# Products of ones in TensorE's waits ahead of the first pass of an attention-and-feed-forward kernel

## The chip, the core and the metric

The kernel runs on one core of one Trainium2 chip. The engines of a core are TensorE (PE; its weight loads are listed apart as PEld), VectorE (DVE), ScalarE (ACT), GpSimd (POOL) and SyncE (SP, which issues nearly all transfers). Each runs its own list of instructions in order and meets the others through counting semaphores. The metric is the device time of one execution in microseconds.

## The reference

`x` is (16, 256, 512), `ctx` the same. The first half is a WKV recurrence along the 256 tokens of each sequence, with the layer-normed `x` as keys and `ctx` as values; the second is a feed-forward layer with weights of four bits and a low-rank addition:

```python
x = x + wkv(time_decay, time_first, layernorm(x), ctx)
h = relu(n @ w_up + b_up + n @ a_up @ b_up_lora)        # n = layernorm(x), 512 -> 2048
x = x + h @ w_down + b_down + h @ a_dn @ b_dn_lora      # 2048 -> 512
# w_up, w_down: (q - 7.5) * scale, one scale per 64 inputs
```

## The kernel before, in words

The work goes over pairs of sequences (512 tokens each), channels on the partitions. The first pair is cut in two halves of 256 tokens, FIRST and SECOND; each half, and then each pair, is a pass of 16 steps (`up` then `down`), three matmuls for each product, since each operand is split in a high and a low part (`n_hi`, `n_lo`, `up_hi`, `up_lo`, `h_hi`, `h_lo`, `dn_hi`, `dn_lo`). Everything is ordered by hand: each engine's list is written out, and a wait blocks what stands behind it on that engine.

Before the first `up` of FIRST, PE has only small work, all of it waiting on others:

- `turn_e(FIRST, c)` (L1517) transposes the exponentials of the keys, two 128x128 blocks for each of four channel groups `c`. ACT scales the result (L782), DVE multiplies it with the values (L1104) and scans (L1090). Between, ACT makes a first guess of the inverse denominator (L803, L805) and DVE refines it (`refine_half` L1166, `refine_rest` L1173), makes the numerator (L1189), and so on for the next `c`.
- `weights(n)` (L1497, L1506 or L1510) transposes a block of four-bit weights and adds the low-rank product; ACT takes the high part (`weight_hi`, L741 or L744), DVE the low part (`weight_lo`, L1056 or L1059).
- `turn_x1_first(c)` (L1532) transposes the sum of `x` and the attention back to tokens; DVE takes its statistics (L1201, L1205), POOL turns them into a scale and a shift (L583 to L588), ACT and DVE normalise one token tile each (L810, L1209).
- `turn_n` (L1540) transposes the normed tokens again; ACT takes the high part (L816), DVE the low part (L1215), for four channel groups in turn, and `up` (L1555, L1557, L1558) begins.

`ones` is a 128x128 tile that ACT writes once, near the start (L864); before the change only `mean` and `variance` read it, from the second pass on. `acc[0]` and `y1[0]` are banks of PSUM that PE writes anew later.

Of the kernel before, what the change touches and what calls it, by code (L numbers as in the profile page):

```python
# [11 lines left out]
P = 128  # L12
# [78 lines left out]
def is_down(n):  # L91

    return n % 4 >= 2


def unit(n):

    return n // 4 * 2 + n % 2
# [20 lines left out]
def up_part(i):  # L119

    return slice(i % 2 * (KT // 2), (i % 2 + 1) * (KT // 2)), slice(i // 2 * 2 * P, (i // 2 + 1) * 2 * P)
# [20 lines left out]
def build(nc, x, x_t, ctx_t, params, q_up, q_dn, w_scales, b_up, b_dn, lora_rows, lora_cols, scratch, out):  # L142
# [8 lines left out]
    with ExitStack() as ctx:  # L151
        def sb(name, shape, dt=F32):
            return ctx.enter_context(nc.sbuf_tensor(name, shape, dt))

        def psum(name):
            return ctx.enter_context(nc.psum_tensor(name, [P, 512], F32))

        def sem(name):
            return ctx.enter_context(nc.semaphore(name))
# [29 lines left out]
        ones = sb("ones", [P, P], F32R)  # L189
# [57 lines left out]
        y1 = [psum("y1_0"), psum("y1_1")]  # L247
        acc = [psum(f"acc{t}") for t in range(KT)]

        def raw_of(n):  # L250
            r = RAW_SLOTS[unit(n)]
            if r == 2:
                return up_hi_place[:, 1 if is_down(n) else 0, HID - D:]
            return (wq_dn if is_down(n) else wq_up)[:, r, :]
# [52 lines left out]
        ones_done = sem("ones_done")  # L307
# [1177 lines left out]
        def _(pe):  # L1485
            def weights(n):


                i, bank = unit(n), weight_bank[n]
                raw = raw_of(n)  # L1490
                pe.wait_ge(scaled, n + 1)
                if n >= EARLY:
                    pe.wait_ge(wlo_done, n - 1)
                for k in range(KT):

                    a = k if is_down(n) else k % 2 * 2 + k // 2
                    nc.tensor.matmul(bank[:, k * P:(k + 1) * P], raw[:, a * P:(a + 1) * P], ident[:],  # L1497
                                     start=(k == 0), stop=False, is_transpose=True, skip_group_check=True)
                q = i // (HT // CUTS)
                pe.wait_ge(*((cols_done, q) if q else (cols_first, 1)))  # L1500
                if not is_down(n):
                    ks, _ = up_part(i)
                    a = i // 2 % 2 * 2 * P
                    for k in (ks.start, ks.start + 1):
                        part = slice(k % 2 * 2 * P, (k % 2 + 1) * 2 * P)
                        last = nc.tensor.matmul(bank[:, part], rows[:, 0, k * P:(k + 1) * P], cols[:, q, a:a + 2 * P],  # L1506
                                                start=False, stop=(k % 2 == 1), skip_group_check=True)
                else:
                    col = cols[:, q, (i % (HT // CUTS)) * P:(i % (HT // CUTS) + 1) * P]
                    last = nc.tensor.matmul(bank[:], col, rows[:, 1, :], start=False, stop=True,  # L1510
                                            skip_group_check=True)
                last.then_inc(wt_done, 1)

            def turn_e(js, c):

                for j in js:
                    last = nc.tensor.transpose(turn[c % 2][:, j * P:(j + 1) * P], mix[:, j, c * P:(c + 1) * P],  # L1517
                                               ident[:])
                last.then_inc(et_done, 1)
# [8 lines left out]
            def turn_x1_first(c):  # L1528

                pe.wait_ge(res_done, c + 1)  # L1530
                for j in FIRST:
                    last = nc.tensor.transpose(acc[j][:, c * P:(c + 1) * P], x_even[:, c, j * P:(j + 1) * P], ident[:])  # L1532
                    if c == KT - 1:
                        last.then_inc(yt_done, 1)

            def turn_n(u, js, k, bank):
                if k == 0:
                    pe.wait_ge(n_done, tokens(u, js) + len(js))
                for j in js:
                    last = nc.tensor.transpose(bank[:, j * P:(j + 1) * P], xin[:, j, k * P:(k + 1) * P], ident[:])  # L1540
                last.then_inc(nt_done, 1)

            def up(u, js, i):


                cols = columns(js)
                if js != FIRST or i >= 2:
                    pe.wait_ge(relu_done, HT * u + i - 1)
                if js == FIRST:
                    pe.wait_ge(wlo_done, i // 2 * 4 + 2)  # L1550
                cut = slice(i * P, (i + 1) * P)
                for k in range(KT):
                    if i == 0:
                        pe.wait_ge(nlo_done, KT * u + k + 1)
                    nc.tensor.matmul(y1[i % 2][:, cols], up_hi[:, k, cut], n_hi[:, k, cols], start=(k == 0),  # L1555
                                     stop=False)
                    nc.tensor.matmul(y1[i % 2][:, cols], up_hi[:, k, cut], n_lo[:, k, cols], start=False, stop=False)  # L1557
                    last = nc.tensor.matmul(y1[i % 2][:, cols], up_lo[:, k, cut], n_hi[:, k, cols], start=False,  # L1558
                                            stop=(k == KT - 1))
                last.then_inc(up_done, 1)  # L1560

            def down(u, js, i):
                pe.wait_ge(hlo_done, HT * u + i + 1)
                if js == FIRST:
                    pe.wait_ge(wlo_done, i // 2 * 4 + i % 2 + 3)
                hi, lo = h_hi[slot(js, i)][:, h_columns(js, i)], h_lo[slot(js, i)][:, h_columns(js, i)]
                for t in range(KT):
                    if i == 0 and js == ALL:
                        pe.wait_ge(out_done, KT * (u - 1) + t + 1)
                    cut, bank = slice(t * P, (t + 1) * P), acc_of(js, t)  # L1570

                    begins = i == 0 and (js == ALL or t % 2 == 0)
                    nc.tensor.matmul(bank, dn_hi[:, i, cut], hi, start=begins, stop=False, skip_group_check=js != ALL)  # L1573
                    nc.tensor.matmul(bank, dn_lo[:, i, cut], hi, start=False, stop=False, skip_group_check=js != ALL)  # L1574
                    last = nc.tensor.matmul(bank, dn_hi[:, i, cut], lo, start=False, stop=(i == HT - 1),  # L1575
                                            skip_group_check=js != ALL)
                    if i == HT - 1 and t < KT - 1:
                        last.then_inc(acc_done, 1)
                last.then_inc(down_done, 1)

            def mean(u):
                pe.wait_ge(slo_done, 2 * (u - 2) + 1)
                nc.tensor.matmul(turn[0][:], ones[:], sum_hi[:], start=True, stop=False)
                nc.tensor.matmul(turn[0][:], ones[:], sum_lo[:], start=False, stop=True).then_inc(mean_done, 1)

            def variance(u):
                pe.wait_ge(slo_done, 2 * (u - 2) + 2)
                nc.tensor.matmul(turn[1][:], ones[:], sum_hi[:], start=True, stop=False)
                nc.tensor.matmul(turn[1][:], ones[:], sum_lo[:], start=False, stop=True).then_inc(vari_done, 1)


            pe.wait_ge(id_done, 1)
            pe.wait_ge(e_done, len(FIRST))
            turn_e(FIRST, 0)
            turn_e(FIRST, 1)
            pe.wait_ge(ref_done, 2)
            turn_e(FIRST, 2)
            pe.wait_ge(rows_done, 2)
            weights(0)
            pe.wait_ge(ref_done, 4)  # L1600
            turn_e(FIRST, 3)
            turn_x1_first(0)
            weights(1)
            turn_x1_first(1)
            weights(2)
            turn_x1_first(2)
            turn_x1_first(3)
            pe.wait_ge(e_done, JT)
            pe.wait_ge(ref_done, 2 * KT)
# [2 lines left out]
            pe.wait_ge(pasta_done, 3 * KT)  # L1612
            weights(3)
            pe.wait_ge(wlo_done, 1)
            for k in range(KT):
                if k == KT - 1:
                    pe.wait_ge(wlo_done, 2)
                turn_n(0, FIRST, k, n_bank[k])


            for i in range(HT):
                n = EARLY + 2 * i
# [22 lines left out]
            for i in range(HT):  # L1645
                up(1, SECOND, i)
                if i < 2:
                    down(0, FIRST, HT - 2 + i)
                else:
                    down(1, SECOND, i - 2)  # L1650
                if i == 10:
                    pe.wait_ge(ones_done, 1)
                    mean(2)
                if i == 13:
                    variance(2)
# [63 lines left out]
```

## Time and profile before

| | |
|---|---|
| three executions | 789.21, 790.62, 790.85 us; median 790.62 us |
| the profiled execution | 788.97 us, of which the profile's span is 787.1 us |
| PE busy | 761.2 us, 97% of the span |
| DVE, ACT, POOL busy | 541.9, 333.8, 319.2 us |

The span runs from the first to the last instruction; 1.9 us of the profiled execution lie around it. A busy share is a mean over the whole span, in which the first 35 us are a small part. The times of an instruction are its start and its duration; matmuls overlap, so the pitch of a run of equal matmuls (start to start) says how fast PE works, and the duration of one says how long its result takes.

### The profile page before, as it was taken

To read this page: it belongs to the slowest core of one execution; us is meant where nothing else is said; L and a number is where in the kernel's file an instruction comes from. 1 tells how busy PE (TensorE), PEld (TensorE's weight loads), DVE (VectorE), ACT (ScalarE), POOL (GpSimd) and SP (SyncE) were. 2 spreads that over 40 slices of the span, in tenths; PEclk is the share of its full clock that TensorE was granted. 3 is DMA by queue.
4 is the path that set the end of the run, shared out by engine and by line. 5 is a ranking of instruction groups with operands and counts; after the bars stand their busy time and mean duration, and the time that the engine had idled before them with its cause. 6 is when DMAs were issued, how large, how long until landed. Compare 5 with 4: busy or idle time off the path is not lost.

```text
span 787.1 us, 10870 instructions
## 1 busy us (share of the span) xinstructions
PE 761.2 (97%) x3708; PEld 633.2 (80%) x3708; DVE 541.9 (69%) x740; ACT 333.8 (42%) x591; POOL 319.2 (41%) x289
## 2 busy tenths in 40 slices
PE   2799999999999999999999999999999999999998
PEld 2698999988888888888888888888888888888886
DVE  7898899699847995588855997479936998420001
ACT  5786854444344324343344433343243433422221
POOL 6597555274322642154421733245411642212121
PEclk9999999999999999999999999999999999999999
DMA  8455410242005300143005220053004200010001
GB/s 262 146 180 177 129 61 1 78 150 96 0 1 187 94 13 1 53 134 107 0 0 166 74 53 0 3 184 107 0 0 125 88 0 0 0 54 0 1 1 54
DMA packets 34462, 54.68 MB, mean 69 GB/s; under 512 B 7968, under 2 KB 10016, under 8 KB 34432
## 3 DMA queue, kind: packets, MB, share of 16 engines
q1 hardware_dynamic: 34288, 54.32, 22.0%
q8 instruction: 14, 0.23, 0.1%
q14 instruction: 16, 0.13, 0.1%
q10 hardware_dynamic: 144, 0.00, 0.0%
HBM read 45.89 MB, written 8.42 MB: 69 GB/s over the span
## 4 chain that ended last, share of the span: by engine, by line
PE 86%; DVE 8%; ACT 2%; issue 2%; DMA 1%; POOL 0%; DVEq 0%; ACTq 0%; POOLq 0%
PE y L1558 14%; PE acc L1575 14%; PE acc L1574 14%; PE acc L1573 14%; PE y L1557 14%; PE y L1555 14%; DVE past L1090 2%; DVE st L1079 1%; PE acc L1497 1%; DVE den L1173 1%; DVE den L1166 1%; DMA wq_dn<-in_q_dn 0%; DVE dn_lo L1059 0%; DVE kv L1104 0%; DVE den L1125 0%
## 5 line engine op out<-in xcount | busy, mean ns | idle before, releaser
L622 POOL TENSOR_TENSOR h_lo<-relu,h_hi 128x512 fp32r<-128x512 f32 (+1 forms) x137 | 176.5, 1289 | 367.5 <-ACT relu L858 344.3
L852 ACT ACTIVATE h_hi<-y,bias_up 128x512 fp32r<-128x512 f32 (+1 forms) x144 | 92.1, 639 | 318.9 <-PE y L1558 317.2
L1558 PE MATMUL y<-n_hi,up_lo 128*128 128x512 f32 (+1 forms) x576 | 215.0, 373 | 0.0
L1575 PE MATMUL acc<-h_lo,dn_hi 128*128 128x512 f32 (+1 forms) x576 | 213.3, 370 | 0.0
L1557 PE MATMUL y<-n_lo,up_hi 128*128 128x512 f32 (+1 forms) x576 | 213.2, 370 | 0.0
L1573 PE MATMUL acc<-h_hi,dn_hi 128*128 128x512 f32 (+1 forms) x576 | 212.3, 369 | 0.7 <-POOL h_lo L622 0.7
L1574 PE MATMUL acc<-h_hi,dn_lo 128*128 128x512 f32 (+1 forms) x576 | 212.6, 369 | 0.0
L1555 PE MATMUL y<-n_hi,up_hi 128*128 128x512 f32 (+1 forms) x576 | 212.6, 369 | 0.0
L1557 PEld LDWEIGHTS y<-n_lo,up_hi 128*128 128x128 f32 x576 | 108.7, 189 | 21.8
L1573 PEld LDWEIGHTS acc<-h_hi,dn_hi 128*128 128x128 f32 x576 | 108.3, 188 | 21.1 <-POOL h_lo L622 0.9
L1574 PEld LDWEIGHTS acc<-h_hi,dn_lo 128*128 128x128 f32 x576 | 108.3, 188 | 21.0
L1555 PEld LDWEIGHTS y<-n_hi,up_hi 128*128 128x128 f32 x576 | 108.8, 189 | 20.2
L1558 PEld LDWEIGHTS y<-n_hi,up_lo 128*128 128x128 f32 x576 | 108.5, 188 | 19.6
L1575 PEld LDWEIGHTS acc<-h_lo,dn_hi 128*128 128x128 f32 x576 | 108.2, 188 | 19.4
L858 ACT ACTIVATE relu<-y,bias_up 128x512 f32<-128x512 f32 (+1 forms) x144 | 91.3, 634 | 0.0
L1136 DVE RECIPROCAL den<-den 128x512 f32<-128x512 f32 x24 | 80.5, 3353 | 0.8
L1345 DVE SCALAR_TENSOR_TENSOR x_odd<-acc,bias_dn,x_odd 128x512 f32<-128x512 f32 x16 | 11.4, 751 | 86.1 <-PE acc L1575 86.1
L594 POOL TENSOR_TENSOR mix<-mix,den 128x512 f32<-128x512 f32 x28 | 44.3, 1581 | 57.3 <-DVE mix L1186 57.3
L1090 DVE TENSOR_TENSOR_SCAN past<-omega,ea 128x255 f32<-128x255 f32 x56 | 49.8, 929 | 0.0
L1090 DVE TENSOR_TENSOR_SCAN past<-omega,kva 128x255 f32<-128x255 f32 x60 | 45.8, 801 | 0.3
L1278 DVE SCALAR_TENSOR_TENSOR past<-turn,past 128x512 f32<-128x512 f32 x7 | 4.8, 692 | 48.8 <-ACT past L838 48.8
L791 ACT ACTIVATE kva<-kv,alpha 128x512 f32<-128x512 f32 (+1 forms) x32 | 22.2, 695 | 34.2 <-DVE kv L1104 33.8
(158 smaller groups left out, 732.3 us busy)
## 6 DMA issues: line engine op xcount, KB each, us to landing
vin<-in_ctx_t SPq DMA_DIRECT2D x28, 256.0 KB, 4.8
mix<-in_x_t SPq DMA_DIRECT2D x24, 256.0 KB, 3.3
x_odd<-in_x_t SPq DMA_DIRECT2D x16, 256.0 KB, 3.4
out<-x_even SPq DMA_DIRECT2D x16, 256.0 KB, 5.4
out<-x_odd SPq DMA_DIRECT2D x16, 256.0 KB, 5.6
wq_up<-in_q_up SPq DMA_DIRECT2D x12, 256.0 KB, 3.5
wq_dn<-in_q_dn SPq DMA_DIRECT2D x12, 256.0 KB, 3.7
bc<-scratch SPq DMA_DIRECT2D x6, 512.0 KB, 4.4
```

The source lines that it names most:

```text
L594: nc.gpsimd.tensor_tensor(mix[:, c, :], mix[:, c, :], den[:], ALU.mult).then_inc(wkv_done, 1)
L622: nc.gpsimd.tensor_tensor(h_lo[s][:, part], relu[:, relu_columns(js, i)], h_hi[s][:, part].bitcast(F32), ALU.subtract).then_inc(hlo_done, 1)
L852: nc.scalar.activation(h_hi[s][:, part], y1[i % 2][:, cols], ACT.Relu, bias=bias_up[:, i:i + 1]).then_inc(hhi_done, 1)
L858: nc.scalar.activation(relu[:, rpart], y1[i % 2][:, cols], ACT.Relu, bias=bias_up[:, i:i + 1]).then_inc(relu_done, 1)
L1090: nc.vector.tensor_tensor_scan(state[:, a + 1:a + SEQ], omega[:, c:c + 1].broadcast_to([P, SEQ - 1]), step[:, a:a + SEQ - 1], 0.0, ALU.mul ...
L1136: nc.vector.reciprocal(den[:], den[:]).then_inc(rec_done, 1)
L1555: nc.tensor.matmul(y1[i % 2][:, cols], up_hi[:, k, cut], n_hi[:, k, cols], start=(k == 0), stop=False)
L1557: nc.tensor.matmul(y1[i % 2][:, cols], up_hi[:, k, cut], n_lo[:, k, cols], start=False, stop=False)
L1558: last = nc.tensor.matmul(y1[i % 2][:, cols], up_lo[:, k, cut], n_hi[:, k, cols], start=False, stop=(k == KT - 1))
L1573: nc.tensor.matmul(bank, dn_hi[:, i, cut], hi, start=begins, stop=False, skip_group_check=js != ALL)
L1574: nc.tensor.matmul(bank, dn_lo[:, i, cut], hi, start=False, stop=False, skip_group_check=js != ALL)
L1575: last = nc.tensor.matmul(bank, dn_hi[:, i, cut], lo, start=False, stop=(i == HT - 1), skip_group_check=js != ALL)
```

## The change

A function `busy` multiplies `ones` with `ones` into a bank whose contents are not needed, `times` times over. Seven calls of it are put between PE's steps ahead of the first `up`. The places are columns of `acc[0]` that `turn_x1_first` has not written yet, and at last `y1[0]`, which `turn_n` writes anew. PE now waits for `ones` at the very start and no longer at `mean(2)`. No other engine's list changes.

```diff
+            def busy(times, place):
+                n = place.shape[1]
+                of = ones[:, None, :].broadcast_to([P, n // P, P])
+                for _ in range(times):
+                    nc.tensor.matmul(place.rearrange("p (a b) -> p a b", b=P), ones[:], of, start=True, stop=True,
+                                     skip_group_check=True)
+            pe.wait_ge(ones_done, 1)
+            busy(14, acc[0][:])
             pe.wait_ge(id_done, 1)
             pe.wait_ge(e_done, len(FIRST))
             turn_e(FIRST, 0)
             turn_e(FIRST, 1)
+            busy(9, acc[0][:])
             pe.wait_ge(ref_done, 2)
             turn_e(FIRST, 2)
             pe.wait_ge(rows_done, 2)
             weights(0)
+            busy(5, acc[0][:])
             pe.wait_ge(ref_done, 4)
             turn_e(FIRST, 3)
             turn_x1_first(0)
             weights(1)
+            busy(10, acc[0][:, 2 * P:4 * P])
             turn_x1_first(1)
             weights(2)
+            busy(10, acc[0][:, 2 * P:4 * P])
             turn_x1_first(2)
+            busy(12, acc[0][:, 3 * P:4 * P])
             turn_x1_first(3)
...
             weights(3)
             pe.wait_ge(wlo_done, 1)
+            busy(10, y1[0][:])
             for k in range(KT):
...
                 if i == 10:
-                    pe.wait_ge(ones_done, 1)
                     mean(2)
```

On PE, from the start of the program to the first block of weights (`mix` holds the exponentials, `turn` the transposed ones, `wq_up` the raw weights; L1597 is the new matmul):

```order
 L1484 UNCONDITIONAL_BRANCH
-L1517 MATMUL turn<-ident,mix 128x128 x6
+L1597 MATMUL acc<-ones 128x512 x14
+L1517 MATMUL turn<-ident,mix 128x128 x4
+L1597 MATMUL acc<-ones 128x512 x9
+L1517 MATMUL turn<-ident,mix 128x128 x2
 L1497 MATMUL y_0<-ident,wq_up 128x128 x4
 L1506 MATMUL y_0<-dn_lo,rows 128x256 x2
+L1597 MATMUL acc<-ones 128x512 x5
```

The transposes of `c` 0 and 1 now stand behind fourteen products of 512 columns, that of `c` 2 behind nine more, and five follow the first block of weights.

On PE, from the third block of weights to the transposes of the normed tokens (`x_even` holds the sum of `x` and the attention, `x_odd` the normed tokens):

```order
+L1597 MATMUL acc<-ones 128x256 x10
+L1532 MATMUL acc<-ident,x_even 128x128 x2
+L1597 MATMUL acc<-ones 128x128 x12
+L1532 MATMUL acc<-ident,x_even 128x128 x2
 L1517 MATMUL turn<-ident,mix 128x128 x4
 L1497 MATMUL acc<-ident,wq_dn 128x128 x4
 L1510 MATMUL acc<-rows,dn_lo 128x512
+L1597 MATMUL y_0<-ones 128x512 x10
 L1540 MATMUL y_0<-ident,x_odd 128x128 x2
```

The last two `turn_x1_first` have twelve products of 128 columns between them, and `turn_n` stands behind ten of 512 columns.

## Rows read from the trace of the kernel before

**Rows 1.** The page: the clock granted to TensorE in 40 slices, tenths of full speed.

```profile
PEclk9999999999999999999999999999999999999999
```

**Rows 2.** Stages (us; busy us of each engine, instructions; granted clock, DMA share, GB/s).

```profile
15.00:20.00 5.00, 3.41 (x15) 2.82 (x13) 4.77 (x14) 3.68 (x10) 4.03 (x6) 1.00 0.53 148
...
135.00:780.00 645.00, 644.53 (x2831) 522.61 (x2832) 421.65 (x515) 241.82 (x395) 233.92 (x180) 1.00 0.17 54
...
200.00:400.00 200.00, 200.00 (x861) 161.19 (x860) 149.76 (x184) 78.76 (x128) 76.36 (x59) 1.00 0.18 58
```

**Rows 3.** PE in order of time (start, duration, us), ahead of the first pass.

```profile
8.82 1.08 PE L1517 MATMUL turn<-ident,mix 128*128 128x128 f32 x4 [8.82 <-ACT mix L752]
14.05 0.69 PE L1517 MATMUL turn<-ident,mix 128*128 128x128 f32 x2 [4.14 <-DVE den L1173]
...
15.24 0.78 PE L1506 MATMUL y<-dn_lo,rows 96*128 96x256 f32 x2
17.41 0.69 PE L1517 MATMUL turn<-ident,mix 128*128 128x128 f32 x2 [1.39 <-DVE den L1173]
...
19.03 0.77 PE L1506 MATMUL y<-dn_lo,rows 96*128 96x256 f32 x2
20.35 0.69 PE L1532 MATMUL acc<-ident,x_even 128*128 128x128 f32 x2 [0.55 <-POOL x_even L605]
...
22.83 0.69 PE L1532 MATMUL acc<-ident,x_even 128*128 128x128 f32 x2 [0.52 <-POOL x_even L605]
25.09 0.69 PE L1532 MATMUL acc<-ident,x_even 128*128 128x128 f32 x2 [1.57 <-DVE x_even L1159]
...
27.14 0.78 PE L1510 MATMUL acc<-rows,dn_lo 96*128 96x512 f32 x1
```

**Rows 4.** PE in order of time, at and after the start of the first pass.

```profile
29.88 0.66 PE L1540 MATMUL y<-ident,x_odd 128*128 128x128 f32 x2 [1.96 <-ACT x_odd L810]
...
32.34 0.41 PE L1555 MATMUL y<-n_hi,up_hi 128*128 128x256 f32 x1
32.55 0.41 PE L1557 MATMUL y<-n_lo,up_hi 128*128 128x256 f32 x1
...
33.85 0.60 PE L1497 MATMUL acc<-ident,up_hi_place 128*128 128x128 f32 x4
...
35.21 0.28 PE L1555 MATMUL y<-n_hi,up_hi 128*128 128x256 f32 x1
35.33 0.28 PE L1557 MATMUL y<-n_lo,up_hi 128*128 128x256 f32 x1
...
41.65 0.38 PE L1517 MATMUL turn<-ident,mix 128*128 128x128 f32 x2
```

**Rows 5.** ACT in order of time.

```profile
2.47 0.31 ACT L864 ACTIVATE ones<-relu 128x128 fp32r<-128x128 f32 x1
...
28.96 0.77 ACT L810 ACTIVATE x_odd<-acc,shift,rstd 128x512 f32<-128x512 f32 x1
30.58 0.38 ACT L816 ACTIVATE n_hi<-y 128x256 fp32r<-128x256 f32 x1 [0.84 <-PE y L1540]
```

**Rows 6.** DVE in order of time.

```profile
10.07 0.42 DVE L1104 TENSOR_TENSOR kv<-turn,vin 128x256 f32<-128x256 f32 x1 [0.54 <-ACT turn L782]
...
15.96 0.42 DVE L1166 TENSOR_TENSOR den<-den,turn 128x256 f32<-128x256 f32 x1
...
19.32 0.42 DVE L1166 TENSOR_TENSOR den<-den,turn 128x256 f32<-128x256 f32 x1 [0.20 <-ACT turn L805]
...
28.86 0.81 DVE L1209 TENSOR_SCALAR x_odd<-acc,rstd,shift 128x512 f32<-128x512 f32 x1 [0.99 <-POOL shift L588]
...
32.61 1.28 DVE L1059 TENSOR_TENSOR dn_lo<-acc,dn_hi 128x512 fp32r<-128x512 f32 x2
```

**Rows 7.** The chain that ended last (start, us, engine, tile, line), behind the first `up`.

```profile
33.21 0.68 DVE dn_lo L1059
...
34.26 0.51 ACT kva L791
```

## The prediction

> **What bounds the kernel.** I read the stages first. From 135 to 780 us PE is busy 644.53 of 645 us [rows 2]: there PE's own work is the time, and nothing that the change touches is in it. What the change can move is when that stretch begins, so the question is what the first 35 us are worth and how much of it reaches 135 us.
>
> Then PE in order of time. The granted clock reads full speed in every slice [rows 1], so it doesn't tell the early stretch from the rest; the pitch of equal products does. At 32.34 and 32.55 us two products of 256 columns follow each other in 0.21 us (256 columns at 1.2 GHz are 0.213), at 35.21 and 35.33 us in 0.12 us, which is the 2.4 GHz level with little lost [rows 4]. So PE works at the lower level until about 33 us, and it rises after PE has been busy without a break since 29.88 us. Two transposes take 0.69 us ahead of that (0.66 at 29.88 us) and 0.38 us at 41.65 us [rows 3, 4]: 0.31 us less for each pair at the higher level. Four transposes end in 1.08 against 0.60 us, which makes the pitch of 128 columns (1.08 - 0.69) / 2 = 0.20 us low and (0.60 - 0.38) / 2 = 0.11 us high.
>
> Last, who waits for PE there. DVE is the busiest engine from 15 to 20 us, 4.77 of 5 us [rows 2], and PE's waits end with DVE, POOL or ACT [rows 3, 4]. PE being slow costs only where DVE or ACT idles for it.
>
> **What the clock's early rise is worth.** I follow the chain from the first transpose.
>
> 1. `turn_e(FIRST, 0)` at 8.82 us. DVE's product at 10.07 us idles 0.54 us for ACT, which idles for this pair [rows 3, 6]. The pair is 0.31 us shorter, less than the idle time, so all of it passes: -0.31.
> 2. `turn_e` at 14.05 us. The refinement that hangs on it, at 15.96 us, shows no idle time on DVE [rows 6]: nothing.
> 3. `turn_e` at 17.41 us. Its refinement at 19.32 us idles 0.20 us [rows 6]. The pair gives up to 0.31, the idle time caps it: -0.20.
> 4. 25.09 to 27.92 us: `turn_x1_first(3)`, four `turn_e` and `weights(3)`, whose last matmul ends at 27.14 + 0.78 [rows 3]. At the higher level this is shorter by over 1 us (ten transposes at 0.11 for 0.20 alone are 0.9), but it releases ACT's work ahead of the normalising at 28.96 us, and DVE's half of the same step starts at 28.86 us, on POOL's shift [rows 5, 6]. ACT can come forward to that point only: -0.10.
> 5. `turn_n` at 29.88 us: ACT's high part at 30.58 us idles 0.84 us for the first pair [rows 4, 5]. That pair takes 0.66 and then 0.38, less than the idle time: -0.28.
> 6. The first `up`, from then to 33.85 us, is at the lower level in its first three quarters. PE saves about half a microsecond more here, but what follows is DVE and ACT's work: the low parts, `dn_lo` at 32.61 us (two, 1.28 us), and the chain of waits runs on over DVE at 33.21 and ACT at 34.26 us [rows 6, 7]. Nothing of it counts in the sum; 0.5 is the bound on the other side.
>
> Sum: 0.31 + 0.20 + 0.10 + 0.28 = 0.89 us. Everything later (raw weights are loaded when PE has used the place before) is released by these engines, so the stretch from 135 us starts 0.9 us earlier.
>
> **What the groups cost.** All that matters is that each ends before the step behind it is released. No row shows a product of `ones` with 512 columns in this stretch. Low, it is bounded by two of 256 columns, 0.43 us; high, by the steady stretch, 861 matmuls in 200 us or 0.23 us each [rows 2]. By place, with the clock up from the second group on; starts and releases are those of before [rows 3, 4] less what the steps ahead have saved on DVE's chain and on PE:
>
> - First group: `ones` is there at 2.47 + 0.31 = 2.78 us [rows 5]. Fourteen at the lower level end by 2.8 + 6.0 = 8.8 us, as the release comes at 8.82; a rise on the way only shortens it. The bound: 0.1 us late.
> - Second: from about 9.3, nine by 0.23 end at 11.4; release 13.7.
> - Third: from about 14.8, five by 0.23 end at 15.9; release 17.1.
> - Fourth, ten of 256 columns by 0.12: from about 18.3 to 19.5; release about 20.0.
> - Fifth: 20.9 to 22.1; release 22.3.
> - Sixth, twelve by 0.06 to 0.11 (half of 256 columns, or a transpose): 22.6 to 23.9; release 24.6.
> - Seventh, ten by 0.23: 26.2 to 28.5; release 29.2.
>
> So each fits, the fifth with 0.2 us to spare, the fourth with 0.5. These hide in PE's own idle time, on a bank that nobody reads then: cost 0 as long as the clock is up.
>
> The profiled execution takes 788.97 us (span 787.1): 788.97 - 0.89 = 788.08. It lies 0.24 to 1.88 us under the three executions, whose median is 790.62; from that median the sum gives 789.7. The clock's rise at 33 us hangs on when PE got dense, and it may come later in some executions of before, which adds to what is saved; I put a further 0.2 us in for it and forecast 789.5 us. A measurement of this kernel can't tell less than about 0.2%, 1.6 us, from no change.
>
> **The rivals.**
>
> - **The clock does not hold between the groups.** Between the second group and the seventh PE still has idle stretches of 0.2 to 2.3 us by the list above, and most of its other work is transposes. From 15 to 20 us PE was busy 3.41 of 5 us, with transposes and small products, and the clock stayed low [rows 2]; at 33.85 us, behind dense products, transposes run at the higher level [rows 4]. The trace shows no falling, so it can't exclude it. If it falls in each gap, terms 3 to 5 go and term 1 stays: 0.3 us saved at best, 790.3 us, no change that can be told. The Trainium skill (TensorE: Matmul & The Clock Gate, Part 4: PE-mode transpose) says that transposes do not count as activity of PE in the way that products do. By that rule only the groups themselves would hold the clock; the 3.41 busy us from 15 to 20 us agree with it.
> - **Slower: the groups are too long because the clock is low in them.** At the lower level the third group goes from 15.24 + 0.43 = 15.7 to 15.7 + 5 x 0.43 = 17.8 us, 0.4 past the release at 17.41. The fourth goes from 19.46 to 21.6, 1.2 past 20.35 us; the fifth from about 23.3 to 25.4, 2.6 past 22.83; the sixth (twelve by 0.11 to 0.20) from 25.9 to 27.2 or 28.3, 2.1 to 3.2 past 25.09 us [rows 3]. The last one is in front of the statistics on which both halves of the normalising wait, so it counts in full: 790.62 + 2.1 to 3.6 (with the third's 0.4), 792.7 to 794.2 us. It decides from the sixth on: with the clock up by then nothing remains but the third's 0.4, against which term 1's 0.31 stands. Against it: with groups this long PE would have no gap from 14 us on, and dense work is what went ahead of the rise at 33 us.
> - **More than the sum.** If the three executions lie over the profiled one because their clock rose later, the groups, which start at 2.8 us in each, take that away too: all come to 788.1 us, 0.3% under the median. The 0.5 us of step 6 goes the same way.
> - **It does nothing.** Products of a constant might not raise the clock at all, or the first group ends late at 8.9 us: then either the price of the second rival, or 790.6.
>
> **How the numbers follow.** Forecast (clock up from the first group and held, 788.9 to 790.1 by the bounds of the terms, step 6 and the spread): 0.55. More than the sum: 0.20. Clock falls between, or nothing: 0.14. Slower: 0.11. The forecast's own range reaches past 0.2% in about one execution in five, 0.11; with 0.20 that is 0.31 faster. Slower 0.11, the rest, 0.58, within 0.2%. The range takes in the case of more at 788.1 and the smaller part of the slower case: 787.8 to 791.6 us.
>
> **What would show it.** The first new products at a pitch of 0.43 us and the last of the first group at 0.23; the transposes at about 8.5 to 8.8 us in 0.38 us; DVE's 0.54 us at its first product down to 0.2, its 0.20 us at the third refinement gone; `turn_n` at about 29.2 us, the first `up` at a pitch of 0.12 us from its first product, ACT's first high part of the normed tokens at 29.7 us. Wrong it would be if a pair behind the fourth group is again 0.69 us, if a step starts right at a group's end (PE late, not its releaser), or if DVE's work at 33 us is earlier by 0.9 us and the stretch from 135 us is not, since a transfer that isn't released by these engines sets it.

## The result: 0.19% faster, at the edge of what can be told

| | before | changed |
|---|---|---|
| median of 20 executions each | 790.0 us (789.13 to 790.85) | 788.26 us (787.33 to 789.91) |
| ratio | | 0.9981, 95% interval 0.9974 to 0.9987 |
| profiled execution, its span | 788.97, 787.1 us | 787.7, 785.7 us |

The ratio is 1.5 us (1.0 to 2.1) of 790. The forecast, 789.5 against 790.62, is a ratio of 0.9986 and lies in that interval; the span shows 1.4 us less where the sum had 0.9.

PE of the changed kernel in order of time (start and duration in us; x is the number of matmuls merged into a row), which answers to [rows 3, 4]:

```profile
2.83 4.94 PE L1597 MATMUL acc<-ones 128*128 128x512 f32 x14 [2.83 <-ACT ones L864]
8.84 0.63 PE L1517 MATMUL turn<-ident,mix 128*128 128x128 f32 x4 [1.06 <-ACT mix L752]
9.23 2.33 PE L1597 MATMUL acc<-ones 128*128 128x512 f32 x9
13.98 0.44 PE L1517 MATMUL turn<-ident,mix 128*128 128x128 f32 x2 [2.42 <-DVE den L1173]
...
17.22 0.44 PE L1517 MATMUL turn<-ident,mix 128*128 128x128 f32 x2 [0.83 <-DVE den L1173]
...
21.04 1.36 PE L1597 MATMUL acc<-ones 128*128 128x256 f32 x10
22.42 0.44 PE L1532 MATMUL acc<-ident,x_even 128*128 128x128 f32 x2
22.62 1.53 PE L1597 MATMUL acc<-ones 128*128 128x128 f32 x12
24.68 0.44 PE L1532 MATMUL acc<-ident,x_even 128*128 128x128 f32 x2 [0.54 <-DVE x_even L1159]
...
26.07 2.43 PE L1597 MATMUL y<-ones 128*128 128x512 f32 x10
29.25 0.44 PE L1540 MATMUL y<-ident,x_odd 128*128 128x128 f32 x2 [0.75 <-DVE x_odd L1209]
```

The pairs of transposes take 0.44 or less where they took 0.69 us. Each group but one ends with idle time behind it, so PE waits for its releasers and not they for PE; the fifth alone runs straight into `turn_x1_first(2)` at 22.42 us, and that is not late either: POOL's `x_even` ends 0.05 us ahead of it, as it did before the change (0.06). In the first group the clock rises, as the stretches of its own line show (busy us, matmuls in brackets):

```profile
2.80:4.50 1.70, 1.67 (x4) 1.38 (x5) 1.00 1.03 311
4.50:6.20 1.70, 1.70 (x5) 1.29 (x5) 1.00 0.61 216
6.20:7.90 1.70, 1.58 (x7) 0.94 (x5) 1.00 0.96 355
```

Four or five in 1.7 us, then seven (one that straddles an edge is counted on both sides): from 0.43 to 0.23 us each, with a rise at about 6 us. The granted clock's column (the third from the end) says 1.00 in all three, as it did before the change: it does not show the low level ahead of the first rise. A fall behind that rise it does show, as 0.50 (in the run with the first group alone, below).

So the mean granted clock of an execution tells whether the clock fell once it had risen: in the profiles of this case a fall goes with 0.998 or less, none with 0.999 or 1.000. It is 0.999 or 1.000 in all 102 executions of the kernel before that stand beside the runs below, and in 7 of the 20 of the changed kernel; in the other 13 it is 0.996 to 0.998. The profiled execution is one of the 7. The medians are 787.77 us for the 7 and 788.49 us for the 13: in most executions the clock did not hold all the way, and they are faster than before all the same.

DVE of the changed kernel, which answers to [rows 6]:

```profile
6.33 0.76 DVE L1035 CAST rows<-x_odd 96x512 fp32r<-96x512 f32 x2 [0.91 <-DMA x_odd<-in_lora_rows]
...
10.03 0.40 DVE L1104 TENSOR_TENSOR kv<-turn,vin 128x256 f32<-128x256 f32 x1
...
15.79 0.40 DVE L1166 TENSOR_TENSOR den<-den,turn 128x256 f32<-128x256 f32 x1
...
18.88 0.42 DVE L1166 TENSOR_TENSOR den<-den,turn 128x256 f32<-128x256 f32 x1
...
28.39 0.81 DVE L1209 TENSOR_SCALAR x_odd<-acc,rstd,shift 128x512 f32<-128x512 f32 x1 [1.00 <-POOL shift L588]
30.15 0.42 DVE L1215 TENSOR_TENSOR n_lo<-y,n_hi 128x256 fp32r<-128x256 f32 x1 [0.95 <-ACT n_hi L816]
30.49 0.75 DVE L1215 TENSOR_TENSOR n_lo<-acc,n_hi 128x256 fp32r<-128x256 f32 x2
31.15 0.41 DVE L1215 TENSOR_TENSOR n_lo<-y,n_hi 128x256 fp32r<-128x256 f32 x1
31.48 1.28 DVE L1059 TENSOR_TENSOR dn_lo<-acc,dn_hi 128x512 fp32r<-128x512 f32 x2
```

Against [rows 6] the first product is only 0.04 us earlier, the second refinement 0.17, the third 0.44, the normalising 0.47, and `dn_lo` 1.13 us. The first product no longer idles for ACT, but it has not moved: DVE comes to it late, since it waited 0.91 us for the low-rank rows (`x_odd<-in_lora_rows`), which landed 0.65 us later than in the profile of before.

ACT of the changed kernel, which answers to [rows 5]:

```profile
28.39 0.78 ACT L810 ACTIVATE x_odd<-acc,shift,rstd 128x512 f32<-128x512 f32 x1 [1.00 <-POOL shift L588]
29.73 0.39 ACT L816 ACTIVATE n_hi<-y 128x256 fp32r<-128x256 f32 x1 [0.56 <-PE y L1540]
30.01 0.65 ACT L816 ACTIVATE n_hi<-acc 128x256 fp32r<-128x256 f32 x2
```

The last row tells what the prediction left out: two high parts in 0.65 us, where before they took 0.81:

```profile
31.00 0.81 ACT L816 ACTIVATE n_hi<-acc 128x256 fp32r<-128x256 f32 x2
```

The stretch that PE bounds is as it was, only sooner, 645.00 of 645 us [rows 2]:

```profile
135.00:780.00 645.00, 645.00 (x2832) 522.86 (x2831) 421.13 (x513) 240.84 (x393) 233.78 (x178) 1.00 0.17 54
```

### The profile page after: what moved, and what is told of

Its sections match the earlier page's. It is cut to its first block, busy times and chain, and to the rows that moved or that the text cites. A ratio compares the mean times of both kernels' runs of the same rounds, so it can differ in the third digit from the quotient of the medians.

```text
span 785.7 us, 11008 instructions
## 1 busy us (share of the span) xinstructions
PE 769.5 (98%) x3778; PEld 639.6 (81%) x3778; DVE 542.4 (69%) x740; ACT 333.8 (42%) x591; POOL 319.5 (41%) x289
## 4 chain that ended last, share of the span: by engine, by line
PE 86%; DVE 9%; issue 2%; ACT 1%; DMA 1%; POOL 0%; SPq 0%; DVEq 0%; POOLq 0%; ACTq 0%
PE y L1558 14%; PE acc L1575 14%; PE acc L1574 14%; PE acc L1573 14%; PE y L1557 14%; PE y L1555 14%; DVE past L1090 2%; PE acc L1497 1%; DVE st L1079 1%; DVE den L1166 1%; DVE den L1173 1%; DMA x_odd<-in_lora_rows 1%; DVE mix L1189 1%; DVE dn_lo L1059 1%; DVE kv L1104 1%
## 5 line engine op out<-in xcount | busy, mean ns | idle before, releaser
L1558 PEld LDWEIGHTS y<-n_hi,up_lo 128*128 128x128 f32 x576 | 108.2, 188 | 19.7
L1345 DVE SCALAR_TENSOR_TENSOR x_odd<-acc,bias_dn,x_odd 128x512 f32<-128x512 f32 x16 | 11.4, 751 | 86.1 <-PE acc L1575 86.1
```

## The experiments

Theory A: the clock must be raised and then held, group by group, and the gain passes through the steps that the prediction listed. Against it stood B (once up, it stays up), C (the last group has all the gain) and, from the profiles on, D (the landing of the low-rank rows sets DVE's start, and so what the early steps are worth).

**Only the first group.** The six other calls are taken out.

```diff
             busy(14, acc[0][:])
...
-            busy(9, acc[0][:])
...
-            busy(5, acc[0][:])
```

> Only the first group (14 products) is left, the other six are taken out. Theory A (the later groups are what holds the clock): within the group the pitch falls from 0.43 to 0.23 us, but the clock falls again in the waits behind it, so the pairs of transposes at 14 and 17 us take 0.69 us again and the first up starts at 0.21 us per 256 columns; time 789.9, within 0.2 us of before (790.0). Rival B (once up, the clock stays up over waits of 2 to 4 us): pairs at 0.44 us to the end, time as with all seven groups, 788.3.

789.85 us, ratio to before 1.0001 (0.9992 to 1.0011): nothing is left of the gain. PE, in order of time:

```profile
2.83 6.29 PE L1597 MATMUL acc<-ones 128*128 128x512 f32 x14 [2.83 <-ACT ones L864]
8.95 0.60 PE L1517 MATMUL turn<-ident,mix 128*128 128x128 f32 x4
15.03 0.69 PE L1517 MATMUL turn<-ident,mix 128*128 128x128 f32 x2 [5.47 <-DVE den L1173]
```

Four transposes in 0.60 us right behind the group, a pair in 0.69 us after 5.47 us of waiting. The clock fell in the wait, and the stretch that follows has it at 0.50:

```profile
14.00:36.00 22.00, 14.99 (x63) 12.84 (x63) 18.87 (x47) 15.50 (x34) 13.12 (x19) 0.50 0.51 146
```

B is out. PE's wait for `ones` stands at the start in this run too, so moving it gains nothing. In this execution the clock had risen only at the group's end (6.29 us for fourteen), so even the moment of the rise differs from one execution to another.

**Only the seventh group.**

```diff
-            busy(14, acc[0][:])
...
-            busy(12, acc[0][:, 3 * P:4 * P])
...
             busy(10, y1[0][:])
```

> Only the seventh group (10 products of 512 columns, ahead of turn_n) is left. Theory A: PE comes to it at the lower level at about 28 us, the group needs 2.6 to 4.3 us where 2 us are free, so turn_n starts 1 to 2 us late at about 31 us, and what the higher level gives back behind it (0.5 us) does not pay for that: 790.5 to 791.5. Rival C (all the gain is made at turn_n and the first up, so this group alone has it): 788.8 to 789.2.

789.7 us, ratio 0.9999 (0.9990 to 1.0008): C is out, and A's price was too high for the median. In the profiled execution (790.33 us) it went as A had it:

```profile
27.80 4.12 PE L1597 MATMUL y<-ones 128*128 128x512 f32 x10
31.76 0.38 PE L1540 MATMUL y<-ident,x_odd 128*128 128x128 f32 x2
```

Nearly all of it at the lower level, and `turn_n` 1.9 us later than before [rows 4]. Why the other executions lose less stays open.

**All but the seventh group.**

```diff
-            busy(10, y1[0][:])
```

> The first six groups without the seventh: PE then waits from about 26 to 29.3 us. Theory A: the clock falls in that wait, turn_n takes 0.66 us for its first pair and the low parts of the normed tokens come at 0.42 instead of 0.33 us, so 0.5 us of the gain (0.22 at turn_n, 0.28 behind it) are lost: 788.8. Rival B (it stays up): 788.3, pairs of turn_n at 0.44 us.

789.3 us, ratio 0.9994 (0.9985 to 1.0003), half a microsecond more than A expected and no longer told from before. PE:

```profile
8.77 2.31 PE L1597 MATMUL acc<-ones 128*128 128x512 f32 x9
15.22 0.69 PE L1517 MATMUL turn<-ident,mix 128*128 128x128 f32 x2 [4.14 <-DVE den L1173]
...
16.99 2.33 PE L1597 MATMUL acc<-ones 128*128 128x512 f32 x5
19.12 0.63 PE L1517 MATMUL turn<-ident,mix 128*128 128x128 f32 x2
...
22.25 0.38 PE L1532 MATMUL acc<-ident,x_even 128*128 128x128 f32 x2
...
31.43 0.66 PE L1540 MATMUL y<-ident,x_odd 128*128 128x128 f32 x2 [3.12 <-DVE x_odd L1209]
```

The clock falls ahead of `turn_n`, as expected. But it had also fallen behind the second group, where the wait was 4.14 instead of 2.42 us in this execution: the rows came to DVE at 7.58 us instead of 6.33. The third group then ran at the lower level and was late: `turn_e(FIRST, 3)` starts without a wait, 0.60 us after DVE's result at 18.52 us, where it was 0.05 us in the changed kernel. Only behind it was the clock back. That is where D comes from, and so the lost half microsecond is not the seventh group's alone.

**Transposes in place of products.** One group only.

```diff
-                    nc.tensor.matmul(place.rearrange("p (a b) -> p a b", b=P), ones[:], of, start=True, stop=True,
-                                     skip_group_check=True)
+                    nc.tensor.transpose(place[:, 0:P], ident[:], ident[:])
...
-            busy(14, acc[0][:])
+            busy(34, acc[0][:])
```

> One group only, the first, made of 34 transposes of the identity instead of 14 products of ones. If transposes raise the clock as products do, the pitch falls from 0.20 to 0.11 us within the group, as with the products, some 3 us after its start at 1.6 us. If they do not (what the Trainium skill, TensorE: Matmul & The Clock Gate, Part 4, says of them), the pitch is 0.20 us to the group's end at about 8.4 us. Time as before either way, 789.1 to 790.9.

The stretches of that line:

```profile
1.50:3.50 2.00, 1.94 (x9) 1.94 (x10) 1.00 0.87 230
3.50:5.50 2.00, 2.00 (x12) 2.00 (x11) 1.00 1.11 300
5.50:7.50 2.00, 1.91 (x17) 1.67 (x15) 1.00 0.96 322
```

From 5.5 us on 17 in at most 2 us, where 9 to 12 were before: transposes without gaps raised the clock too. Here the measurement differs from what the prediction cited of the Trainium skill (TensorE: Matmul & The Clock Gate, Part 4), and it decides.

**The changed kernel again.** Nothing is edited.

> The changed kernel itself once more, to stand beside the next three on one chip and to give a second profile. Theory A with a second part, D (in each execution the low-rank rows land at another moment, 5.7 to 7.6 us in the profiles so far, and hold up DVE's first statistics and its first product, so term 1 is worth 0.0 to 0.3 us and the wait behind the second group is longer or shorter): 788.0 to 788.9, and a first DVE product at 9.8 to 11.3 us that follows the rows' landing by 3.6 us. Rival B (the clock holds by itself): the same time, and no pair of transposes at 0.69 us whatever the landing.

788.68 us, ratio 0.9990 (0.9981 to 0.9999). The mean granted clock is 0.996 to 0.998 in 9 of the 11 executions (median 789.1 us), and the profiled one, the fastest, is one of the other two. Rows on DVE at 6.38 us, first product at 10.08: 3.70 us later, as in every profile in which DVE was late. Here is D over the profiles in which DVE has the whole split between its two sets of statistics (all in us; the times are the starts of DVE's rows for the cast of the low-rank rows, the first product and `dn_lo`):

| kernel | cast | first product | `dn_lo` | `dn_lo` less cast | span |
|---|---|---|---|---|---|
| before | 5.68 | 10.07 (waits for PE) | 32.61 | | 787.1 |
| changed | 6.33 | 10.03 | 31.48 | 25.15 | 785.7 |
| changed again | 6.38 | 10.08 | 31.52 | 25.14 | 785.7 |
| longer groups (below) | 6.80 | 10.50 | 31.94 | 25.14 | 786.1 |
| no first group (below) | 7.89 | 11.58 | 33.38 | 25.49 | 787.5 |
| one group of transposes | 6.74 | 10.45 | 32.97 | 26.23 | 787.8 |
| only the first | 7.38 | 11.08 | 33.60 | 26.22 | 788.7 |
| all but the seventh | 7.58 | 11.27 | 34.17 | 26.59 | 788.3 |
| only the seventh | 6.50 | 10.19 | 33.93 | 27.43 | 788.4 |
| sixth group too long (below) | 7.97 | 11.66 | 35.77 | 27.80 | 789.9 |

From 6.3 us on the product follows the cast by 3.69 to 3.71 us. The fifth column is free of the landing: 25.15 us with the clock held throughout, 26.2 where it is low from the first wait on. So the groups are worth 1.1 us at `dn_lo` even where term 1 is worth nothing, a fall behind the second group costs 0.35 in the run without the first group, two falls (all but the seventh) take more than the 1.1, and a seventh group alone costs 1.2 us in that execution. And the span less the start of `dn_lo` is 754.1 to 755.1 us throughout: what is won or lost ahead of it reaches the end almost one to one.

**The rows later.** Loaded behind the four tiles of `x`, split behind both sets of statistics.

```diff
+            for j in SECOND:
+                load_mix(0, j)
             sp.dma_start(rows_raw, lora_rows).then_inc(lora_in, 16)
             load_v(0, FIRST, 0)
-            for j in SECOND:
-                load_mix(0, j)
...
-            split_rows()
             stats1(1, SECOND, [mix[:, j, :] for j in SECOND], SECOND)
+            split_rows()
```

> The changed kernel with the low-rank rows loaded after the four tiles of x, and split on DVE after both sets of statistics instead of between them. Theory D: DVE no longer waits 0.3 to 2.5 us for the rows between the statistics; its first product comes at 9.8 to 10.3 us in each execution, 0.1 to 1.2 us earlier than in the changed kernel, and the time is 0.3 to 0.9 us lower, about 787.7 where the changed kernel has 788.3. Rival E (the same bytes must land, so the wait only goes to the end of the row): first product at 10 to 11.3 us as now, no difference.

788.47 us, ratio 0.9983 (0.9974 to 0.9992): not told apart from the changed kernel. The wait went to the end, as E said, and the clock fell in all 11 executions (mean granted clock 0.996 to 0.998); in the profile the wait behind the second group is 3.07 us.

```profile
8.36 0.76 DVE L1035 CAST rows<-x_odd 96x512 fp32r<-96x512 f32 x2 [0.36 <-DMA x_odd<-in_lora_rows]
9.03 1.39 DVE L1039 TENSOR_TENSOR rows<-x_odd,rows 16x512 fp32r<-16x512 f32 x2
10.45 0.42 DVE L1104 TENSOR_TENSOR kv<-turn,vin 128x256 f32<-128x256 f32 x1
```

**Longer groups.**

```diff
-            busy(9, acc[0][:])
+            busy(17, acc[0][:])
...
-            busy(5, acc[0][:])
+            busy(8, acc[0][:])
...
-            busy(10, y1[0][:])
+            busy(12, y1[0][:])
```

> The changed kernel with the second group at 17 instead of 9 products, the third at 8 instead of 5, the seventh at 12 instead of 10. Theory A: the waits that are left behind the second and third group go from 2.4 to 0.6 us and from 0.8 to 0.1, so the clock holds in executions where it fell, and the time is 0.2 to 0.5 us lower than the changed kernel's. Rival B (it holds anyway): no difference; the third group may even be 0.1 us late.

788.3 us, ratio 0.9986 (0.9977 to 0.9995); the intervals can't part it from the changed kernel. In its profile the second wait is 1.47 us and the pair behind it 0.44, in an execution whose rows came at 6.80 us. The mean granted clock is 0.998 or less in 3 of the 11 executions, where the changed kernel of the same series has 9 of 11. So the longer groups do hold the clock more often, as A said; what that is worth in the median is not told from nothing.

**Both.** The two edits above together.

> The later rows and the longer groups together. Theories A and D: the two gains add, 0.5 to 1.2 us under the changed kernel. Rivals B and E: as the changed kernel. A third case: with DVE's first product earlier, the second group's 17 products (9.2 to 13.1 us) end close to the release at 13.7 us but before it.

788.11 us, ratio 0.9980 (0.9971 to 0.9989). The direction fits, and the clock fell in only 1 of the 11 executions; the interval overlaps that of the changed kernel (0.9974 to 0.9987 over 20 executions).

**Half of the split off DVE**, on top of the longer groups: ACT casts the second half, POOL takes its low part.

```diff
-                for w in range(2):
+                for w in range(1):
                     nc.vector.tensor_copy(rows[:, w, :], rows_raw[:, w, :]).then_inc(rows_hi, 1)
...
+            nc.scalar.activation(rows[:, 1, :], rows_raw[:, 1, :], ACT.Copy).then_inc(rows1_hi, 1)
...
             residual(0, FIRST, 0)
+            nc.gpsimd.tensor_tensor(low, rows_raw[DN:DN + RANK, 1, :], low.bitcast(F32),
+                                    ALU.subtract).then_inc(rows1_done, 1)
             weight_scale(2)
```

> The longer groups, and half of the split of the low-rank rows taken off DVE: ACT casts the second half behind the exponentials, POOL takes its low part behind the first residual, PE waits for it only ahead of the third block of weights. Theory D (DVE's work between the rows' landing and its first product, 3.6 us, is what term 1 ran into): DVE's first product comes 1.1 us sooner after the rows' landing, or at ACT's scaled exponentials at 9.8 us if that is later; time 0.3 to 1.0 us under that of the longer groups alone (788.3): 787.3 to 788.0. Rival E: ACT's extra cast comes in front of the scaled exponentials and, where the rows land after 8.7 us, holds them up; POOL's extra step of about 1 us holds up the third block: no gain, 788.3 or more.

788.88 us, ratio 0.9990 (0.9981 to 0.9999): no gain. The first product did come sooner, at 9.68 us with the rows at 6.51, and now it waits for ACT again. It was lost later. DVE, and then POOL:

```profile
16.78 1.52 DVE L1199 SCALAR_TENSOR_TENSOR mix<-kv,beta,past 128x256 f32<-128x256 f32 x1
```

```profile
16.75 1.26 POOL L665 TENSOR_TENSOR rows<-x_odd,rows 16x512 fp32r<-16x512 f32 x1
```

The numerator that takes 0.47 us in the changed kernel (17.09 us there) takes 1.52 where POOL's step stands beside it.

**Half of the split, POOL's step sooner**, ahead of the first block's scales; the third group at 5 again.

```diff
+            nc.gpsimd.tensor_tensor(low, rows_raw[DN:DN + RANK, 1, :], low.bitcast(F32),
+                                    ALU.subtract).then_inc(rows1_done, 1)
             weight_scale(0)
...
             residual(0, FIRST, 0)
-            nc.gpsimd.tensor_tensor(low, rows_raw[DN:DN + RANK, 1, :], low.bitcast(F32),
-                                    ALU.subtract).then_inc(rows1_done, 1)
             weight_scale(2)
```

> As the run with half of the split moved, but POOL takes the low part ahead of the first block's scales (where it idled 0.6 us) instead of behind the first residual, where DVE's numerator took 1.52 instead of 0.47 us while POOL's step ran; third group at 5 again, second 17, seventh 12. Theory F (DVE and POOL slow each other when both work on tiles outside PSUM at once; that 1.05 us ate the 0.4 to 1.1 us won at DVE's start): the numerator is back at 0.5 us, dn_lo comes at 31.1 to 31.5 us and the time is 787.2 to 787.9. Rival G (POOL's extra 1.3 us itself is the loss, wherever it stands, since the blocks' scales and residuals queue behind it): dn_lo at 32 us or later, time 788.5 or more.

787.95 us, ratio 0.9982 (0.9973 to 0.9991), the lowest median of all and not told from the changed kernel. DVE:

```profile
5.70 0.42 DVE L1044 CAST rows<-x_odd 96x512 fp32r<-96x512 f32 x1 [0.37 <-DMA x_odd<-in_lora_rows]
...
9.68 0.42 DVE L1113 TENSOR_TENSOR kv<-turn,vin 128x256 f32<-128x256 f32 x1 [1.16 <-ACT turn L789]
...
13.52 0.86 DVE L1198 SCALAR_TENSOR_TENSOR mix<-kv,beta,past 128x256 f32<-128x256 f32 x1
...
16.98 0.47 DVE L1198 SCALAR_TENSOR_TENSOR mix<-kv,beta,past 128x256 f32<-128x256 f32 x1
...
31.36 1.28 DVE L1068 TENSOR_TENSOR dn_lo<-acc,dn_hi 128x512 fp32r<-128x512 f32 x2
```

The numerator beside the moved step is back at 0.47 us, the one before it has 0.86 instead of 0.66, and `dn_lo` is where F had it; the time is just above F's range and under that of G, though the intervals do not part it from the run before; it is the rows that decide between F and G. With the rows as early as in the profile of before, term 1 is there: the first product waits for ACT, 0.39 us sooner than in [rows 6].

**The sixth group too long.**

```diff
-            busy(12, acc[0][:, 3 * P:4 * P])
+            busy(36, acc[0][:, 3 * P:4 * P])
```

> The changed kernel with 36 instead of 12 products in the sixth group. It prices the slower rival. At 0.11 us each the group then takes 4.2 us from 22.6 and ends at 26.8, 2.1 us past the release of turn_x1_first(3) at 24.7. Theory (what is late in front of the statistics counts in full): DVE's statistics start about 2.0 us later than in the changed kernel and the time is 788.3 + 2.0 = 790.3. Rival (the wait is taken up, since ACT and POOL have idle time there): 788.3 to 789.

790.59 us, ratio to before 1.0010 (1.0001 to 1.0019): 1.9 us over the changed kernel's second series, 2.3 over its first. DVE waits for PE in front of the statistics, and about all of it counts:

```profile
29.43 1.29 DVE L1201 BATCH_NORM_STATS2 st<-acc 128x6 f32<-128x512 f32 x2 [1.77 <-PE acc L1532]
```

**No first group.**

```diff
-            busy(14, acc[0][:])
```

> The changed kernel without its first group; groups two to seven stay. Theory A: PE comes to the second group at the lower level (9 products by 0.43 from 9.9 to 13.7 us, clock up near its end), so the transposes of the first two channel groups take 1.08 us instead of 0.63, and the rest is as with all seven; 0.0 to 0.3 us lost by when the rows land: 788.3 to 788.8. Rival (the first group has to raise the clock, or the second and third run low and late): third group late by 0.4 us or more, 789 to 790.

788.42 us, ratio 0.9985 (0.9975 to 0.9994), as A had it: the second group raises the clock in the first one's place. PE:

```profile
9.15 3.64 PE L1597 MATMUL acc<-ones 128*128 128x512 f32 x9
15.53 0.69 PE L1517 MATMUL turn<-ident,mix 128*128 128x128 f32 x2 [2.74 <-DVE den L1173]
...
17.30 2.03 PE L1597 MATMUL acc<-ones 128*128 128x512 f32 x5
19.17 0.38 PE L1517 MATMUL turn<-ident,mix 128*128 128x128 f32 x2
```

Nine in 3.64 us, so the rise came in the group; the clock fell once more behind it and was back with the third's end. The granted clock shows such a fall in 2 of the 10 executions. So the first group has no share of the gain that can be told.

## Why the prediction was right, and which terms were off

In the profiled execution the mechanism was the one forecast: PE at the higher level from the first group on, groups that fit, and a gain that passes through DVE and ACT to the stretch that PE bounds. In most executions one step of it failed: the clock did not hold between the groups. The change is faster all the same, since the later groups bring the clock back.

That the forecast came so near is in part luck. The term that is too large (1) and those that are too small (2 and 6) partly cancel; the saving in the median is one over executions in which the clock mostly fell; the median of three executions it started from, 790.62 us, lies 0.6 above that of twenty; and the further 0.2 us for a later rise in some executions of before rests on no run, as there is one profile of that kernel. The sizes, term by term, by how much sooner each step starts than in the profile of before:

| step | forecast | measured | |
|---|---|---|---|
| 1, first product | 0.31 | 0.04 | mis-sized: DVE itself came late |
| 2, second refinement | 0 | 0.13 | mis-sized: 0.17 less the 0.04 |
| 3, third refinement | 0.20 | 0.27 | 0.44 less 0.17 |
| 4, normalising on ACT | 0.10 | 0.13 | 28.96 to 28.39 is 0.57, less 0.44 |
| 5, `turn_n`, first pair | 0.28 | 0.28 | 30.58 to 29.73 is 0.85, less 0.57; see below |
| 6, to `dn_lo` | 0 | 0.28 | mis-sized: 1.13 less 0.85 |
| sum at `dn_lo` | 0.89 | 1.13 | |

- **Term 1 failed** in size. It took the idle time of one execution, 0.54 us for ACT, as the room that a shorter pair can use. That room hangs on when the rows land. Where DVE starts on them at 6.3 us it is busy until its product, and a faster pair is worth next to nothing; with half of the split moved, DVE does wait for ACT (rows at 5.70 and 6.51 us). It was lost here and then given back by the other terms.
- **Term 2** was called nothing, because no idle time is shown at 15.96 us. Some 0.1 us came all the same: the refinement started 0.44 us after the operation ahead of it (15.52 us) before and 0.34 us after it now (15.45 us), so a tenth had been a wait that the row does not show as idle.
- **Term 5** has its size by two parts: a first pair behind a wait takes 0.44 us, not 0.38, so ACT follows it 0.22 us sooner (0.48 instead of 0.70 us after its start), and PE starts 0.06 us sooner after the normalising (0.86 instead of 0.92).
- **Term 6** failed: "what follows is DVE and ACT's work" was not all of it. ACT's high parts went at the pace of PE's four pairs of `turn_n`, two of them in 0.81 us before and 0.65 after, and DVE's low parts behind them. The 0.28 us lie inside the 0.5 that the prediction kept as a bound.
- The remaining 0.3 us, from 1.13 at `dn_lo` to 1.4 in the span, appear behind it. The span less the start of `dn_lo` is 754.5 us before and 754.2 after; it is 755.1 in the run with the first group alone, which still works at the lower level beyond that point. But the run with the seventh alone also has 754.5, with the clock up. This part stays open.
- **The groups' fit** was right within half a microsecond where the clock held: forecast ends of the second to seventh at 11.4, 15.9, 19.5, 22.1, 23.9 and 28.5 us, measured 11.6, 16.4, 19.7, 22.4, 24.2 and 28.5. The fifth, forecast to have 0.2 us to spare, has none.
- **That the clock holds between the groups** is the step that failed in most executions. In both profiles of the changed kernel it held, but by the granted clock it fell in 13 of 20 and 9 of 11 executions. Four other profiles show how (without the first group, rows later, sixth too long, without the seventh): behind a second wait of 2.74 to 4.46 us the third group ran at the lower level, in part or throughout, and `turn_e(FIRST, 3)` started 0.33 to 0.60 us after its releaser. From the first product to the third refinement these take 9.19 to 9.70 us on DVE, against 8.85 in the changed kernel and 9.21 or 9.22 in the three runs with one group only: a fall costs 0.34 to 0.85 us there, and where the third group is latest it leaves DVE later than no groups do. The rival had it cost 0.6 us (terms 3 to 5), and the lateness is about the 0.4 us that the slower rival had for the third group. By the fourth group the clock was up again in all four. How much of the difference between executions with and without a fall is the clock's, and how much that of the late rows which went with it, was not separated. That transposes do not raise the clock, which would have left the holding to the groups alone, is not borne out: the run with transposes raised it with them only.
- **The slower rival** was priced rightly where it was tried: 2.1 us of lateness forecast in front of the statistics gave about 2 us in the time.

Nothing here shows that the changed kernel can be beaten. Three versions have a median at or under 788.3 us, and the interval of each overlaps its own.

## What to carry to other kernels

Before a busy stretch, look at the pitch of equal matmuls: ahead of the first rise the clock's column says 1.00 at the lower level too, and only a later fall shows in it, as 0.50. Where the pitch is twice that of later, filling PE's waits with products nobody needs can be worth it, if each filling ends before the next release and the fillings follow one another up to the busy stretch: the first group alone and the last alone gained nothing, while leaving out the first cost nothing that can be told. Whether the clock holds between them is read from the mean granted clock of many executions; two profiles, both among the fastest, had it hold where most executions did not. What it is worth is the idle time that others spend on PE, wait by wait, and a step whose first pair waits for PE was here paced by PE for all its pairs. An idle time next to a transfer's landing is a sample of one execution: see a second profile before it carries a term.

## What the runs showed of the hardware

- The low-rank rows reached DVE at 5.68 to 7.97 us in executions with the same order of loads, with 1.6 us between the first products that depended on them (10.03 to 11.66 us).
- An operation of DVE on 128x256 elements outside PSUM took 1.52 instead of 0.47 us beside a step of POOL on 16x512, and was back at 0.47 when that step was moved. With one pair of runs that is a strong hint rather than a law of how the two share.
- Transposes without gaps raised TensorE's clock: 12 in 2 us, then 17 in under 2.
- The granted clock in the profile's rows is 1.00 ahead of the first rise, at a pitch of 0.21 us for 256 columns (the kernel before, up to 33 us), and 0.50 at the same pitch once the clock has risen and fallen (the run with the first group alone, 14 to 36 us).
